# Moving one key tile's sum from VectorE to GpSimd, and a masked product from VectorE to ScalarE, in a fused two-layer transformer

**Trace summary.** One profiled execution on the slowest core, in us unless ns is written; L12 is line 12 of the kernel. 1 busy time (PEld: TensorE's weight loads), 2 busy tenths in 40 slices (PEclk: granted clock), 3 DMA queues, 4 the chain that ended last, 5 costly groups with the idle time before them and its releaser, 6 DMA issues.

```text
span 1640.1 us, 31496 instructions
## 1 busy us (share of the span) xinstructions
PE 1409.4 (86%) x11928; PEld 603.7 (37%) x11944; DVE 1278.2 (78%) x2975; ACT 707.1 (43%) x898; POOL 1061.2 (65%) x526
## 2 busy tenths in 40 slices
PE   3577743699999999999999999999999999999866
PEld 2566641233333333333333333333333333333224
DVE  7888877788788888888888888888878878777525
ACT  5223233255445444544454445444544544444423
POOL 5566420067777777777777777777777777777760
PEclk9777776599999999999999999999999999999978
DMA  3000000000000000000000000000000000000000
GB/s 98 1 0 0 23 29 0 1 1 8 8 8 17 8 8 15 15 8 8 16 8 8 8 16 8 8 8 16 8 8 8 16 8 8 8 8 8 15 14 26
DMA packets 37669, 19.96 MB, mean 12 GB/s; under 512 B 27553, under 2 KB 32545, under 8 KB 37409
## 3 DMA queue, kind: packets, MB, share of 16 engines
q1 hardware_dynamic: 37536, 18.16, 4.4%
HBM read 16.84 MB, written 1.18 MB: 11 GB/s over the span
## 4 chain that ended last, share of the span: by engine, by line
PE 43%; DVE 33%; POOL 7%; issue 3%; ACT 2%; POOLq 0%; DVEq 0%
PE ps L677 15%; DVE junk L1086 14%; DVE arena L1142 10%; POOL accP L1286 6%; PE ps L566 5%; PE ps L653 3%; PE ps L659 3%; PE ps L656 3%; PE ps L636 3%; PE ps L604 2%; DVE nmx L1099 2%; PE ps L611 2%; PE ps L582 2%; PE ps L591 1%; DVE arena L1113 1%
## 5 line engine op out<-in xcount | busy, mean ns | idle before, releaser
L1086 DVE CUSTOM_DVE_ANT_0 junk<-ps,dist 128x512 f16<-128x512 f32 x1024 | 663.6, 687 | 219.8 <-PE ps L566 218.1
L1286 POOL TENSOR_TENSOR accP<-accP,big 128x1024 f32<-128x1024 f32 x320 | 753.6, 2355 | 75.9 <-ACT big L858 39.5
L858 ACT ACTIVATE big<-ps 128x1024 f32<-128x1024 f32 x512 | 496.6, 1022 | 636.5 <-PE ps L659 467.0
L679 PE MATMUL ps<-big,arena 128*64 128x512 f32 x1024 | 490.5, 602 | 0.0
L677 PE MATMUL ps<-big,arena 128*64 128x512 f32 x1024 | 490.4, 602 | 0.0
L1282 POOL TENSOR_TENSOR accP<-big 128x1024 f32<-128x1024 f32 x32 | 75.1, 2348 | 347.7 <-ACT big L858 347.7
L1142 DVE TENSOR_REDUCE arena<-big 128x128 f32<-128x512 f32 x256 | 267.5, 1047 | 0.0
L566 PE MATMUL ps<-arena 64*128 64x512 f16 x1024 | 202.9, 391 | 53.9 <-DVE mx L1086 52.4
L677 PEld LDWEIGHTS ps<-big,arena 128*64 128x64 f32 x1024 | 131.4, 137 | 213.7 <-issue 169.0
L653 PE MATMUL ps<-arena 64*128 64x512 f16 x1024 | 195.2, 378 | 0.0
L659 PE MATMUL ps<-arena 64*128 64x512 f16 x1024 | 194.8, 377 | 0.0
(11 more groups left out here) (172 smaller groups left out, 1730.6 us busy)
## 6 DMA issues: line engine op xcount, KB each, us to landing
rec_b<-rec_row SPq DMA_DIRECT2D x62, 128.0 KB, 2.9
BK<-in_bk SPq DMA_DIRECT2D x32, 52.0 KB
big<-in_w SPq DMA_DIRECT2D x1, 1536.0 KB, 6.1
diag<-in_diag SPq DMA_DIRECT2D x8, 128.0 KB
out<-x SPq DMA_DIRECT2D x4, 256.0 KB, 2.3
dist<-in_dist SPq DMA_DIRECT2D x1, 992.0 KB, 5.0
den_c<-den_sb SPq DMA_DIRECT2D x62, 2.0 KB, 2.0
rec_row<-rec_c SPq DMA_DIRECT2D x62, 2.0 KB, 1.8
```

What stands on the lines that cost most here:

```text
L679: nc.tensor.matmul(PV[64:128, :], V1[:, a, J, 64:128], PS[:, place(s), 1, :], start=J == 0, stop=J == NT - 1).then_inc(pv_done, 1)
L858: nc.scalar.activation(PS[:, place(s), :, :], ps[:, b:b + 2, :], ACT.Exp).then_inc(exp_done, 1)
L1086: nc.vector.tensor_tensor_reduce(out=junk[:, g % MXB, :], in0=ps[:, 5 + g % MXB, :], in1=dist[:, c0:c0 + 512], scale=1.0, scalar=-3.0e38, ...
L1286: nc.gpsimd.tensor_tensor(accP[:, u % 2, :, :], accP[:, u % 2, :, :], PS[:, place(s), :, :], ALU.add).then_inc(sum_pool, 1)
```

**Old kernel.**

| quantity | before |
|---|---|
| time, median of 3 (range) | 1642.51 us (1642.09 to 1644.34) |
| profiled execution: time, span | 1641.92 us, 1640.1 us |
| busy in the span: PE, DVE, ACT, POOL | 86%, 78%, 43%, 65% |
| 741 to 1100 us (359 us): busy PE, DVE, ACT, POOL | 341.6, 291.6, 168.5, 267.7 us |
| chain that ended last, whole span | PE 43%, DVE 33%, POOL 7%, ACT 2% |
| GpSimd's additions, first and last start | 335.3 us, 1580.7 us |

**Task.**

```python
xn = layer_norm(x, ln_gamma, ln_beta)
q, k, v = heads(xn @ Wq), heads(xn @ Wk), heads(xn @ Wv)      # 16 heads of 64
att = jnp.einsum('bhid,bhjd->bhij', q, k) / DIM_HEAD ** 0.5
att = att + alibi_bias(S, N_HEADS)[None]                      # -slope * |i - j|
p = jax.nn.softmax(att, axis=-1)
out = jnp.einsum('bhij,bhjd->bhid', p, v)
```

**Change tried.** VectorE sums three tiles instead of four and GpSimd adds thirteen, from a ring of nine slots (twelve slots in all, as before). VectorE's eight pieces lie one in each of the steps 2 to 5 and two in each of 6 and 7, behind the maxima. In the last three units `den` of the unit before is issued in step 2, with its reciprocal two steps behind; elsewhere it stays in step 1. The factor with the slope goes from VectorE's `nmx` product into the constant `qmask`, so that two maxima write `nmx` directly. The masked product that writes `BQ` (`mrow`) goes from VectorE to ScalarE, as four operations of 128 columns.

```diff
@@ -51,10 +51,11 @@
 M_UNIT = 64.0
 D_UNIT = 16.0
 POS_UNIT = 1024.0
-NDVE = 4
-NRING = 8
+NDVE = 3
+NRING = 9
 NADD = NT - NDVE
 PIECES = 8
+PIECES_AT = {2: (0,), 3: (1,), 4: (2,), 5: (3,), 6: (4, 5), 7: (6, 7)}
 AHEAD = 20
 
 NORM_OF = (0, 1, 3, 4)
@@ -90,11 +91,16 @@
              (2, 0): ("v", 2), (2, 3): ("v", 3)}
 
 
+def den_step(u):
+
+    return 2 if u > NU - NQ else 1
+
+
 def side_item(K):
 
     u, k = divmod(K, 8)
     n, qb = divmod(u, NQ)
-    if k == 1:
+    if k == den_step(u):
         return ("den", u - 1) if u else None
     if k == 7:
         return ("out", u - 1) if u else None
...
@@ -834,6 +838,14 @@
                     act.wait_ge(mx_full, g + 1)
                     nc.scalar.copy(V1[:, n % 2, 4 * c:4 * c + 4, :].rearrange("p j d -> p (j d)"),
                                    bank).then_inc(mx_free[g % MXB], 1)
+                elif kind == "mrow":
+                    u = it_[1]
+                    n, qb = divmod(u, NQ)
+                    act.wait_ge(mx_full, g + 1)
+                    for t in range(TPQ):
+                        q0 = QW * qb + P * t
+                        last = nc.scalar.mul(BQ[:, q0:q0 + P], bank[:, 0:P], qmask[:, n, qb, t:t + 1])
+                    last.then_inc(mx_free[g % MXB], 1)
                 elif kind == "den":
                     u = it_[1]
                     act.wait_ge(mx_full, g + 1)
@@ -1092,13 +1104,12 @@
 
                 await_item(dve, NUMBER[("max", NT * u + NT - 1, 1)])
                 await_item(dve, NUMBER[("max", NT * u + NT - 1, 0)])
-                nc.vector.reduce_max(mx1[:, :, :], mx2[:, u % 2, :, :, :], AX.X).then_inc(mx1_done, 1)
-                dve.wait_ge(mx1_done, u + 1)
                 if u:
                     await_item(dve, NUMBER[("mrow", u - 1)])
-                nc.vector.tensor_tensor(nmx[:, :].rearrange("p (o h r) -> p o h r", o=2, h=2)[:, :, :, 0:TPQ],
-                                        bcast(mx1[:, :, :], 1, 2), bcast(bcast(negs[:, u // NQ, :], 2, TPQ), 1, 2),
-                                        ALU.mult).then_inc(nm_done, 1)
+                for copy in range(2):
+                    rows = nmx[:, 64 * copy:64 * copy + 64].rearrange("p (h r) -> p h r", h=2)[:, :, 0:TPQ]
+                    last = nc.vector.reduce_max(rows, mx2[:, u % 2, :, :, :], AX.X)
+                last.then_inc(nm_done, 1)
 
             def item(it_):
@@ -1114,13 +1125,6 @@
                                                    scalar=0.125 if kind == "q" else 1.0,
                                                    in1=HI[:, n % 2, i, cs], op0=ALU.mult,
                                                    op1=ALU.subtract).then_inc(mx_free[g % MXB], 1)
-                elif kind == "mrow":
-                    u = it_[1]
-                    q0 = QW * (u % NQ)
-                    dve.wait_ge(mx_full, g + 1)
-                    nc.vector.tensor_tensor(BQ[:, q0:q0 + QW].rearrange("p (t q) -> p t q", t=TPQ),
-                                            bcast(bank[:, 0:P], 1, TPQ), bcast(qmask[:, u % NQ, :], 2, P),
-                                            ALU.mult).then_inc(mx_free[g % MXB], 1)
                 elif kind == "out":
                     u = it_[1]
                     cs = slice(QW * (u % NQ), QW * (u % NQ) + QW)
@@ -1161,18 +1165,16 @@
                 u, k = divmod(K, 8)
                 if early_pair(K) is not None:
                     maxima(early_pair(K))
-                if k == 3 and u:
+                if k == den_step(u) + 2 and u:
                     reciprocals(u - 1)
-                if 3 <= k < 7:
-                    sum_piece(u, 2 * (k - 3))
                 if late_pair(K) is not None:
                     maxima(late_pair(K))
                 if side_item(K):
                     item(side_item(K))
                 if k == 5 and u + 1 < NU:
                     maxima_done(u + 1)
-                if 3 <= k < 7:
-                    sum_piece(u, 2 * (k - 3) + 1)
+                for i in PIECES_AT.get(k, ()):
+                    sum_piece(u, i)
             u = NU - 1
             g = NUMBER[("den", u)]
             dve.wait_ge(o_done, u)
@@ -1406,10 +1408,12 @@
     qm[:, 4:7] = 1.0
     qm[:, 7:10] = ((np.arange(NT) * P - CENTRE) / POS_UNIT).reshape(NQ, TPQ)
     qm[:, 10:13] = 1.0
-    c["qmask"] = qm.reshape(P, NQ, TPQ)
     per_pair = slopes.reshape(NP, 2)
+    qm = np.repeat(qm[:, :, None], NP, axis=2)
+    for row in range(4):
+        qm[row, 0:TPQ] *= (-D_UNIT / M_UNIT * per_pair[:, row % 2])[None, :, None, None]
+    c["qmask"] = qm.reshape(P, NP, NQ, TPQ)
     c["qscale"] = np.repeat((0.125 / D_UNIT / per_pair).T, D1, axis=0).astype(np.float32)
-    c["negs"] = np.tile((-per_pair * D_UNIT / M_UNIT).astype(np.float32), (P, 1, 1))
     dg = np.zeros((H1, D1, 2, 2, P))
     for h in range(H1):
         for i, p in enumerate(parts(-2.0 * slopes[h:h + 1], 2)):
```

More of the change, by code:

```diff
@@ L211, in build @@
         qscale = sb("qscale", [P, NP], F32)
-        negs = sb("negs", [P, NP, 2], F32)
-        qmask = sb("qmask", [P, NQ, TPQ], F32)
+        qmask = sb("qmask", [P, NP, NQ, TPQ], F32)
         mx2 = sb("mx2", [P, 2, 2, TPQ, 4], F32)
-        mx1 = sb("mx1", [P, 2, TPQ], F32)
         nmx = sb("nmx", [P, P], F32)
@@ L308, in build @@
         hi_done = sem("hi_done")
-        mx1_done, nm_done = sem("mx1_done"), sem("nm_done")
+        nm_done = sem("nm_done")
         qk_done, exp_done, pv_done, pv_evac = (sem(n) for n in ("qk_done", "exp_done", "pv_done", "pv_evac"))
@@ L319, in build @@
         LD0 = 11
-        NCONST = 9
+        NCONST = 8
         block = ctx.enter_context(nc.Block())
@@ L345, in _ @@
                 sp.dma_start(dst[:, :], io[name]).then_inc(ldc, 16)
-            for dst, name in ((relu_w, "relu_w"), (negs, "negs"), (qmask, "qmask")):
-                sp.dma_start(dst[:, :, :], io[name]).then_inc(ldc, 16)
+            for dst, name in ((relu_w[:, :, :], "relu_w"), (qmask[:, :, :, :], "qmask")):
+                sp.dma_start(dst, io[name]).then_inc(ldc, 16)
             def load_tables(n):
```

**Predicted.** It took GpSimd's loop through `den` to bound the unit: 31.9 us of additions and normalisation plus 5.3 make 37.2, taken as 37.3 against 39.0; 1.7 us for each of 31 units gave 53 us less, 1590 us, range 1568 to 1622.

**Outcome.** The kernel now needs 1.8% more time.

| quantity | before | after |
|---|---|---|
| time, median (range) | 1642.3 us (1639.77 to 1644.34) | 1672.7 us (1669.64 to 1674.43) |
| ratio to before, 95% interval | | 1.0184 (1.0163 to 1.0205) |
| span of the profiled execution | 1640.1 us | 1670.4 us |
| busy PE, DVE, ACT, POOL | 1409.4, 1278.2, 707.1, 1061.2 us | 1422.3, 1129.7, 738.7, 1137.7 us |

The change made the kernel 1.8% slower, though VectorE has 148.5 us less to do. The page's chain that ended last shows who took over: POOL had 7% of it and DVE 33% before.

A forecast was written before the change was run, and what follows sets the result against it.

The forecast's parts named there:

- VectorE's relief: VectorE in each unit: about 3.8 us less from shorter sums, `nmx` as a maximum and the masked product moved, nearly all on the chain.
- The limit: GpSimd's loop through `den`: 31.9 us of additions and normalisation plus 5.3 us to the next fifth exponential, 37.2 us per unit.
- the prediction's way to end slower: Reciprocal's row reaches GpSimd some 3 us late, loop 40.2 us, every `den` stalls TensorE, about 1670 us; slower given 0.07.
- its rival: The late reciprocal's row at GpSimd's earlier fourth addition: loop 40.2 us, about 1670 us; chance of slower 0.07.
- the sign of the forecast: Whole kernel: faster, by 53 us to 1590 us; chance 0.88 of a gain over 0.2%.

**Why the prediction was wrong.**

**The main cause.** The thirteenth addition lengthened GpSimd's chain of additions and moved its start ahead of the reciprocal that the normalisation in its midst needs (`rec_b`); and `den`, which stands in TensorE's queue in step 1 of the next unit, waits for the end of that chain with the next unit's scores behind it. With the split of the sums (three tiles on VectorE, thirteen on GpSimd, nine slots) as the only change the kernel took 1670.3 us, as much as with the whole change (1672.7); with all of the change but the split it took 1599.0; with the normalisation four additions later the whole change took 1619.6, and with `den` one step later besides, 1561.0 us, against 1642.3 before. A unit (one of 32) went from 39.53 to 40.54 us on average.

**VectorE's relief was forecast as 3.8 us for each unit, nearly all on the chain.** Right in kind, and too small: a sum went from 1047 to 586 ns where 790 was expected, so eight sums save 3.7 us, not 2.1; the `nmx` product and the masked product saved 1.0 and 0.7 us as forecast. With the split undone, and so the sums as long as before, the rest of the change was worth 2.7%. It could not show in the change itself, where GpSimd held the pace.

**The limit was named and mis-sized.** The prediction said that GpSimd's loop through `den` (first addition, last addition, `den`, the next unit's scores and fifth exponential, next first addition) would allow a unit of 37.2 us: 31.9 for additions and normalisation, 5.3 from `den` to the next fifth exponential. This is the step that failed: the loop measured 40.5. The 3.3 us between lie in three terms. (The 39.0 us that it set against 37.3 as the unit before came from one unit; the mean was 39.53.)

1. The additions: 1.5 us. Thirteen of 2.355 us were added up by their busy time. Each waits for the one before it to be written, and the starts lie 2.50 us apart (eight in 19.84 us, of which the last takes 2.355). With the normalisation moved, so that no other wait is left, additions and normalisation take 33.37 us. The rows in hand said so: twelve took 31.51 us with one gap of 0.77, which leaves 30.74; a thirteenth of 2.50 makes 33.2.
2. The wait for `rec_b`: 0.85 us (34.22 less 33.37). The first addition starts one tile earlier, the fourth ends earlier, and the reciprocal, which comes from `den` by a copy on ScalarE, a DMA, VectorE and a way through DRAM and back, is not there. This was the prediction's way to end slower, given 0.07, with the row 3 us late, a loop of 40.2 us and about 1670 us. That the time came out near 1670 is luck: the wait is 0.85 us on average (0.1 to 2.8), the rest came from the other two terms, and by the prediction's own figures, 1.2 us more in 31 units, its rival would have given some 1680.
3. TensorE's clock, a term that the prediction did not have: 1.0 us. From the end of the last addition to the next first one 6.31 us pass on average: 5.3 to 5.5 in 12 of 28 units, as forecast, and 6.7 to 7.8 in 16, where the clock fell (below).

With the first term alone the loop would be 33.4 + 5.3 = 38.7 us, still below 39.53, and the sign of the forecast would have held; with the wait for `rec_b` gone a unit measured 39.08 and the kernel 1619.6 us. The two terms behind it turned a small gain into a loss.

**The clock.** Stretches of TensorE in the kernel after (us, busy, granted clock as a share of 2.4 GHz, DMA), the first four around a `den` at 1217.38 us that had waited 2.80 us, the last three around one at 1339.85 that had waited 1.69:

```profile
core 0: us, PE busy (x), PEclk, DMA share, GB/s
1212.00:1217.30 5.30, 2.58 (x22) 0.96 0.00 0
1217.30:1219.40 2.10, 2.02 (x6) 0.50 0.00 0
1219.40:1222.00 2.60, 2.60 (x14) 0.82 0.03 1
1222.00:1226.00 4.00, 4.00 (x30) 1.00 0.01 0
1337.00:1339.80 2.80, 1.16 (x12) 1.00 0.00 0
1339.80:1341.00 1.20, 1.15 (x6) 1.00 0.00 0
1341.00:1344.00 3.00, 3.00 (x30) 1.00 0.04 1
```

After the longer idle time the clock is granted at 0.50, which is 1.2 GHz, while `den` runs, and is back at 1.00 by 1222; the four matmuls of `den` take 1.97 us instead of 1.08, and the next first addition comes 6.67 us behind `den` instead of about 5.3. After the shorter one it stays at 1.00. From `den` to the next first addition the granted clock is 0.67 to 0.78 on average in each of the 16 long units and 1.00 in each of the 12 others. In the 16 long units TensorE had waited 1.97 us or more ahead of `den`; of the 12 others nine had waited 1.82 or less and three 3.3 to 3.8, so a long wait brought the lower clock often, not always. Those three, with a long wait and the clock at 1.00, took 5.3 to 5.5 us like the rest of the 12: it is the clock and not the wait itself that lengthens this way. Where the clock fell, the unit paid for the wait a second time. The Trainium skill, "TensorE: Matmul & The Clock Gate", section "HAM oscillation — how this bites in real kernels", describes a matmul kernel in which every group of matmuls starts at the lower clock after its wait for data; the trace agrees in the 16 long units, and not in those three. No run kept the clock up while leaving the wait, so the clock's 1.0 us is read from units of one trace and not from a run of its own.

**`nmx`.** The product of two small SBUF operands took 1221 ns on average and up to 2.29 us for 16 columns; as a maximum it takes 180 ns, here beside additions of GpSimd that take as long as before. The Trainium skill, "SBUF — State Buffer", section "Who interferes with whom", says that a VectorE instruction with two inputs in SBUF contends with a GpSimd instruction that reads SBUF, and that `tensor_reduce` never contends. The trace agrees, and unit by unit: of the 32 products of the kernel before, 21 began with 0.28 us or more of a running addition still to come, took 312 to 2306 ns and ended 0.03 to 0.04 us after that addition; the 11 others, begun with less than 0.1 us of an addition left, between two or with none, took 174 to 177. Of the 64 maxima of the kernel after, 56 lie wholly inside a GpSimd instruction and take 174 to 188 ns all the same.

**What is not the cause.** Neither the masked product on ScalarE (64 of 385 ns in 16 units, with ScalarE 44% busy) nor the late pieces: with both in place and four tiles on VectorE the kernel gained 2.7%. Nor the ring of nine slots: the kernel of 1561.0 us has it.

**What to carry to other kernels.**

An engine with 32% idle time (GpSimd here) can still set the pace, if its chain of dependent work closes a loop through an in-order queue: measure the loop from start to start (first addition, last addition, consumer, next first addition) and compare its slack with the work you add; here the slack was 0.4 to 2 us in most units and the addition cost 2.5. Take the length of a chain from the distance of its starts and not from busy times, and look for what the moved start will now be ahead of, here a reciprocal that came through DRAM. Where the consumer is in an in-order queue, issuing it one step later can be worth more than a lighter engine: 1619.6 to 1561.0 us.

**What the runs showed of the hardware.**

- A sum over four tiles of 128 columns took 1047 ns on VectorE and over three 586: three quarters of the elements in 56% of the time. It was the same in every run with either count (1046 and 1047, 581 to 586); why was not tried.
- Dependent additions on GpSimd, each 2.355 us busy, start 2.50 us apart, in all six kernels; the 0.14 us between them belongs to no busy time.
- A VectorE product of two SBUF operands (16 columns) took 174 to 177 ns where GpSimd's addition left it free, and otherwise lasted until 0.03 to 0.04 us after the end of the addition that was running, up to 2.31 us in all.
- The masked product of 512 columns took 683 ns as one VectorE instruction and 4 times 385 ns as four of 128 columns on ScalarE.
